# Carrying 28 chunks of dense nodes in two prefix-sum stages instead of in blocks 3 and 4 of a graph network

## The chip, the cores and the metric

The kernel runs on one core of a Trainium2 chip. The metric is the device time of the whole kernel in microseconds (us). The kernel before took 10026.6 us, the median of three runs (9991.01 to 10040.15).

## The reference, cut to what matters

Four graph networks run one after the other over 100,000 nodes of 64 features and 25,000 edges. Each one's output is added to its input and the sum is normalised per node:

```python
x = _layernorm(x + _L0_gnn_ref(x, edge_index, W1, b1, W2, b2, pool_w))      # 6 blocks of 2 layers, top-k pooling
x = _layernorm(x + _L1_gnn_ref(x, edge_index))                              # two segment sums
x = _layernorm(x + _L2_gnn_ref(x, edge_attr_64, ..., edge_index))           # two layers, sums of edge attributes
x = _layernorm(x + _L3_gnn_ref(x, edge_weight, src, dst, 100000))
# one layer of the first network:
agg = segment_sum(x[src], dst);  x = x + relu([x, agg] @ W1 + b1) @ W2 + b2
```

Between the blocks, pooling and unpooling set dropped nodes to zero. A node that no edge points to has `agg = 0` in every layer, so its layers depend on nothing but itself.

## The kernel before

Features lie on the 128 partitions (two groups of 64), nodes or edges on the columns, 512 to a chunk. There are two kinds of work.

**Edge rows.** The ends of the edges, 49 chunks in `X`, seven bodies of seven chunks (`BODIES`, `UN`). A layer gathers sums from a table in HBM with indirect DMAs on POOL (`gather`, L384), transposes them on TensorE (`turn`, L399, or L397 where only one half of the rows is wanted), multiplies (L417, L418, L426), and then makes the prefix sums for the next layer: a scan on DVE (`sums_dve`, L327), four transposes (`sums_pe`, L347), a copy on ACT (`sums_act`, L358 or L361) and a store of the table.

**Dense chunks.** All nodes as if without messages, 98 chunks of 1024 nodes in HBM. From block 2 on, one chunk goes through the eight layers that are left in one go, a *chain* of eight steps: a product (`chain_pe_1`, L553), a relu on ACT (`chain_act`, L559), a product (`chain_pe_2`, L564) and an addition on DVE (`chain_dve`, L572), each waiting for the one before. After steps 3 and 5 a mask is applied (L577). A chain begins with L547 (load times factor) and ends with a store (L583). SyncE fetches the next chunk (`chain_sp`) and the mask's rows (`chain_kinds_sp`).

A body of blocks 2 to 5 interleaves seven edge chunks with eight chain steps; each engine's order is written out by hand in `body`, and engines meet by semaphores alone. In blocks 2 to 4 a body carries two chains (`chains(b)` is `(0, 1)`; they use the banks pDH, pDY and pSC, pSE), which takes 84 chunks in 42 bodies; in block 5 it carries one, 14 chunks in 14 bodies. The results of the chains are read again only in the dense stage after barrier 13.

After the six blocks come barrier 8, the first normalisation (`edge_norm` with `Q_RES1`), barrier 9, and then two stages of seven bodies with nothing but prefix sums: **L1A** (gather table 0, transpose a half, scan, store table 1) and **ATTR** (load the edges' attributes, transpose, scan, scale on ACT, store). Per chunk, `turned_sums` on TensorE and `sums_dve`, `sums_act`, `sums_sp` on the others:

```python
def turned_sums(G, S, kk, u):
    turn(pe, G, kk, u, half=True)
    sums_pe(pe, sums(S), kk, u)
```

The bank pGA of `turn` is single: the next `turn` waits until the scan has read it. Behind ATTR, SyncE copies the attribute half of a table within HBM (L1012) before the second normalisation (`Q_L1B`) can have its rows.

Of the kernel before, what the change touches and what calls it, by code (L numbers as in the profile page):

```python
# [26 lines left out]
BF16 = mybir.dt.bfloat16  # L27
# [13 lines left out]
UN = 7  # L41
# [18 lines left out]
def build(nc, x, src, dst, edge_attr, edge_weight, w1, b1, w2, b2, pool_w, r_w1, r_b1, r_w2, r_b2, out):  # L60
    with ExitStack() as ctx:
# [9 lines left out]
        def dram(name, shape, dt=F32):  # L71
# [67 lines left out]
                  for n in range(2))  # L139
# [5 lines left out]
        CW = CHAIN[:, 0:STEPS * (2 * P + 2)].rearrange("p (l n) -> p l n", l=STEPS)
        CIN, CFAC, CX, COUT = (CHAIN[:, STEPS * (2 * P + 2) + k * 2 * COLS:STEPS * (2 * P + 2) + (k + 1) * 2 * COLS]
                               .rearrange("p (h n) -> p h n", h=2) for k in range(4))
        CKIND = CHAIN[:, STEPS * (2 * P + 2) + 8 * COLS:STEPS * (2 * P + 2) + 9 * COLS].bitcast(BF16).rearrange("p (h n) -> p h n", h=2)
        assert STEPS * (2 * P + 2) + 9 * COLS <= 2 * UN * COLS
# [101 lines left out]

        M1_ROW, M2_ROW = 3, 5

        RING = {0: "dense", 2: "dense", 4: "dense", S_L1A: "norm", S_R1: "dense", S_R2: "wide", S_FIN: "norm"}

        def sums(S):

# [246 lines left out]
        CH_READY = [1, 2, 3, 4, 6, 7, 9, 10]  # L504
        CH_MASKED = {3: 1.5, 5: 0.5}

        def chains(b):

            return (0,) if isinstance(b, int) and b == BLOCKS - 1 else (0, 1)

        def chain_place(b, m, kk, h):

            n = (b * 2 + m - 4) * BODIES + kk
            chunk = n + 6 * BODIES if isinstance(b, int) and b == BLOCKS - 1 else n * 2 + h
            return n, chunk

        def chain_weights(sp):
            hold(sp, scanned, 5 * ECH + UN)
            sp.dma_start(CW[:, :, 0:P], WEIGHTS[:, 4:LAYERS, 0:P]).then_inc(w_in, 16)
            sp.dma_start(CW[:, :, P:2 * P + 2], WEIGHTS[:, 4:LAYERS, 2 * P:WIDTH]).then_inc(w_in, 16)  # L520
            for h in range(2):
                chain_fetch(sp, h, h)
# [7 lines left out]
        def chain_sp(sp, b, m, kk, h):  # L530

            n, chunk = chain_place(b, m, kk, h)
            hold(sp, d_res[h], CH_DONE + 1 + n * CH_STATES)
            chain_fetch(sp, chunk + len(chains(b)), h)

        def chain_kinds_sp(sp, b, m, kk, h):
            n, chunk = chain_place(b, m, kk, h)
# [5 lines left out]
        def chain_begin(v, b, m, kk, h):  # L543
            n, _ = chain_place(b, m, kk, h)
            v.wait_ge(d_res[h], CH_DONE + n * CH_STATES)
            v.wait_ge(dx_in[h], CH_IN + 48 + n * 48)
# [19 lines left out]
        def chain_dve(v, b, m, kk, h, s):  # L566
            n, _ = chain_place(b, m, kk, h)
            last = s == STEPS - 1
            if last:
                v.wait_ge(dx_out[h], CH_OUT + n * 16)  # L570
            v.wait_ge(dy_ready[h], CH_DONE + s + 1 + n * STEPS)
            nc.vector.scalar_tensor_tensor(out=COUT[:, h, :] if last else CX[:, h, :], in0=PDY[h][:, :], scalar=CW[:, s, 2 * P + 1:2 * P + 2],  # L572
                                           in1=CX[:, h, :], op0=ALU.add, op1=ALU.add).then_inc(d_res[h], 1)
            if s in CH_MASKED:
                v.wait_ge(kinds_in, n * 64 + 64 if len(chains(b)) == 2 else n * 32 + (6 * BODIES * 32 + 32))
# [292 lines left out]
        def _(sp):  # L868
# [117 lines left out]
            hold(sp, dx_out[0], CH_OUT + 16 * 8 * BODIES)
            hold(sp, dx_out[1], CH_OUT + 16 * 6 * BODIES)
            hold(sp, dx_in[0], CH_IN + 48 * (8 * BODIES + 1))
            hold(sp, dx_in[1], CH_IN + 48 * (6 * BODIES + 1))
# [3 lines left out]
            edge_bodies(sp, lambda kk, u: sums_sp(sp, sums(S_L1B), kk, u))  # L993
# [118 lines left out]
        def _(act):  # L1112
# [132 lines left out]
        def _(pe):  # L1245
# [140 lines left out]
            edge_bodies(pe, lambda kk, u: turned_sums(G_L1A, S_L1B, kk, u))  # L1386
            edge_bodies(pe, lambda kk, u: turned_sums(G_ATTR, S_ATTR, kk, u))
# [43 lines left out]
        def _(v):  # L1431
# [330 lines left out]
```

## Time and profile before

| what | us |
|---|---|
| median of three runs | 10026.6 (9991.01 to 10040.15) |
| the profiled execution, its own time | 9981.16 |
| its span, first to last instruction | 9979.4 |
| TensorE busy, share of the span | 6903.7 (69%) |
| VectorE busy | 4567.4 (46%) |
| GpSimd busy | 4423.1 (44%) |
| ScalarE busy | 3098.0 (31%) |
| mean granted TensorE clock | 0.832 |

Shares over the whole span mix stages with different limits, so what a change in one stage is worth has to be read inside that stage: the windows of the trace cut it at the first instruction of each stage, and the timeline shows which wait ends last there. A granted clock of 1.00 is the level of 2.4 GHz, 0.50 that of 1.2 GHz; a mean between them is a mixture in time.

### The profile page before, as it was taken

The numbers are of one execution on the slowest core, as the hardware profiler recorded it, in microseconds if no ns is written. First come the engines' busy times: TensorE is split into PE (matmuls) and PEld (weight loads), VectorE is DVE, ScalarE is ACT, GpSimd is POOL, SyncE is SP. The second block draws the span as 40 slices with busy tenths as digits, with TensorE's granted clock in tenths as the row PEclk, the third lists the DMA queues.
The fourth block names the chain that finished last, engine by engine and source line by source line (L and its number), as shares of the span: only waits on it lengthen the run. The fifth ranks groups of instructions, "written<-read, shape, count | busy, mean of one in ns | idle before, by whom it ended". The sixth has DMA issues, their size and how long they took to land.

```text
span 9979.4 us, 126981 instructions
## 1 busy us (share of the span) xinstructions
PE 6903.7 (69%) x23020; PEld 3386.1 (34%) x23020; DVE 4567.4 (46%) x7130; ACT 3098.0 (31%) x6766; POOL 4423.1 (44%) x5109
## 2 busy tenths in 40 slices
PE   5566666661798913989889898888743256675973
PEld 1122223221343312444344443433331143334662
DVE  6512224217552276657556566643352243107662
ACT  0022222220243401434344344433320123324751
POOL 0255534650444302544546445465325165650556
PEclk9768887895899956999999999989865568986985
DMA  0123325432877406777668767776545488884541
GB/s 17 36 87 105 102 96 88 62 39 62 151 155 118 99 8 133 106 114 137 97 103 133 109 105 122 124 93 77 68 78 59 80 102 117 102 94 138 176 138 43
DMA packets 1468111, 966.46 MB, mean 97 GB/s; under 512 B 1041861, under 2 KB 1169200, under 8 KB 1467738
## 3 DMA queue, kind: packets, MB, share of 16 engines
q0 software_dynamic: 125440, 134.09, 25.3%
q1 hardware_dynamic: 791026, 559.86, 20.2%
q10 hardware_dynamic: 551498, 270.96, 9.3%
q14 instruction: 104, 0.85, 0.0%
q8 instruction: 43, 0.70, 0.0%
HBM read 680.01 MB, written 291.95 MB: 97 GB/s over the span
## 4 chain that ended last, share of the span: by engine, by line
PE 49%; issue 19%; DVE 9%; POOL 6%; another core or an unknown queue 5%; ACT 4%; SPq 3%; DMA 3%; ACTq 2%; DVEq 1%; POOLq 0%
PE pH L417 5%; PE pH L418 4%; PE pY L426 4%; POOL SCR L384 4%; PE pDH L553 4%; PE pDY L564 4%; PE pSE L564 3%; PE pGA L399 2%; PE pSC L553 2%; DVE SA L327 2%; PE pA L347 2%; PE pDY L481 2%; PE pSE L481 2%; PE pDH L473 2%
## 5 line engine op out<-in xcount | busy, mean ns | idle before, releaser
L384 POOL DMA_INDIRECT SCR<-sums,IST x2744 | 2781.3, 1014 | 1221.5 <-issue 953.8
L379 POOL COPY IST<-SUMI 128x4 int32 x784 | 218.9, 279 | 2752.5 <-DMA sums<-SAT 1579.1
L347 PE MATMUL pA<-IDENT,SA 64*128 64x64 f32 x3528 | 470.0, 266 | 788.9 <-DVE SA L327 466.2
L572 DVE SCALAR_TENSOR_TENSOR SCR<-pDY,SCR 128x512 f32<-128x512 f32 x448 | 336.4, 751 | 1156.7 <-PE pDY L564 659.2
L399 PE MATMUL pGA<-IDENT,SCR 128*128 128x128 f32 x2940 | 505.7, 300 | 503.3 <-DMA SCR<-sums,IST 181.2
L432 ACT ACTIVATE sGA<-pGA 128x512 f32<-128x512 f32 x588 | 350.8, 597 | 1424.8 <-PE pGA L399 701.6
L417 PE MATMUL pH<-X,WED 128*128 x1176 | 659.6, 644 | 101.2 <-issue 57.7
L347 PEld LDWEIGHTS pA<-IDENT,SA 64*128 64x128 f32 x3528 | 343.6, 166 | 1109.8 <-issue 1109.8
L443 DVE SCALAR_TENSOR_TENSOR X<-pY,WED,X 128x512 f32 x588 | 440.5, 749 | 607.6 <-PE pY L426 383.3
L399 PEld LDWEIGHTS pGA<-IDENT,SCR 128*128 128x128 f32 x2940 | 391.1, 155 | 874.3 <-issue 870.8
L426 PE MATMUL pY<-sH,WED 128*128 128x512 f32 x1176 | 630.1, 618 | 53.1 <-ACT sH L438 28.8
L418 PE MATMUL pH<-sGA,WED 128*128 128x512 f32 x1176 | 624.7, 614 | 0.0
L438 ACT ACTIVATE sH<-pH,WED 128x512 f32<-128x512 f32 x588 | 404.2, 687 | 600.7 <-PE pH L418 352.5
L327 DVE TENSOR_TENSOR_SCAN SA<-SCR,SA,X 64x512 f32<-64x512 bf16 x343 | 437.5, 1275 | 321.0 <-ACT X L1205 134.7
L492 DVE SCALAR_TENSOR_TENSOR SCR<-pDY,WDD,SCR 128x512 f32<-128x512 f32 x196 | 147.2, 751 | 892.2 <-PE pDY L481 446.6
L553 PE MATMUL pDH<-SCR 128*128 128x512 f32 x896 | 516.6, 660 | 39.0 <-DVE SCR L547 28.5
L327 DVE TENSOR_TENSOR_SCAN SA<-SK,SA,ZT 64x512 f32<-64x512 bf16 x392 | 500.4, 1276 | 87.7 <-DVE ZT L319 65.4
L564 PE MATMUL pDY<-sDH,SCR 128*128 128x512 f32 x896 | 472.7, 609 | 74.8 <-ACT sDH L559 50.4
L358 ACT ACTIVATE SAT<-pA 128x256 f32<-128x256 f32 x343 | 130.6, 381 | 1146.6 <-PE pA L347 948.3
L384 POOL DMA_INDIRECT SCR<-sums_and_attrs,IST x392 | 392.9, 1002 | 171.9 <-issue 141.9
L384 POOL DMA_INDIRECT SCR<-in_x,IST x392 | 372.7, 951 | 150.9 <-issue 113.6
L361 ACT ACTIVATE SAT<-pA,KEPT 128x64 f32<-128x64 f32 x1372 | 319.2, 315 | 250.6 <-PE pA L347 171.9
(273 smaller groups left out, 12237.5 us busy)
## 6 DMA issues: line engine op xcount, KB each, us to landing
SCR<-edge_factors SPq DMA_DIRECT2D x980, 128.0 KB
SCR<-dense_and_x_cols SPq DMA_DIRECT2D x394, 256.0 KB, 2.7
dense_and_x_cols<-SCR ACTq DMA_DIRECT2D x392, 256.0 KB
sums<-SAT ACTq DMA_DIRECT2D x735, 128.0 KB
SCR<-sums SPq DMA_DIRECT2D x735, 128.0 KB
SCR<-dense_factors SPq DMA_DIRECT2D x396, 128.0 KB
SCR<-sums,IST POOLq DMA_INDIRECT x2744
SK<-keep_row SPq DMA_DIRECT2D x539, 64.0 KB
```

The source lines that it names most:

```text
L327: nc.vector.tensor_tensor_scan(SA[0:C, SLOT[u], :], factors(p, u)[0][0:C, :], data, SA[0:C, SLOT[u - 1], COLS - 1:COLS], ALU.mult, ALU.add ...
L347: ins = nc.tensor.transpose(pA[:, t * C:(t + 1) * C], SA[0:C, SLOT[u], t * P:(t + 1) * P], IDENT[0:C, 0:C])
L384: pool.indirect_dma_start(dest(u, t), None, table, bass.IndirectOffsetOnAxis(IST[:, u, n, t:t + 1], 0)).then_inc(rows_in[u], 16)
L399: ins = nc.tensor.transpose(pGA[:, t * P:(t + 1) * P], GA[:, u, t, :, :].rearrange("p g f -> p (g f)"), IDENT[:, :])
L417: nc.tensor.matmul(pH[:, :], WE[:, 0, :], X[:, cols(kk, u)], start=True, stop=False)
L418: nc.tensor.matmul(pH[:, :], WE[:, 1, :], sGA[:, :], start=False, stop=True).then_inc(eh_ready, 1)
L426: nc.tensor.matmul(pY[:, :], WE[:, 2, :], sH[:, :], start=True, stop=True).then_inc(ey_ready, 1)
L438: nc.scalar.activation(sH[:, :], pH[:, :], ACT.Relu, bias=BE[:, 0:1]).then_inc(eh_relu, 1)
L443: nc.vector.scalar_tensor_tensor(out=X[:, cols(kk, u)], in0=pY[:, :], scalar=BE[:, 1:2], in1=X[:, cols(kk, u)], op0=ALU.add, op1=ALU.add). ...
L481: nc.tensor.matmul(PDY[half][:, :], WD[:, half, 2, :], SDH[half][:, :], start=True, stop=True).then_inc(dy_ready[half], 1)
L553: nc.tensor.matmul(PDH[h][:, :], CW[:, s, 0:P], CX[:, h, :], start=True, stop=True).then_inc(dh_ready[h], 1)
L564: nc.tensor.matmul(PDY[h][:, :], CW[:, s, P:2 * P], SDH[h][:, :], start=True, stop=True).then_inc(dy_ready[h], 1)
```

## The change

Bodies of block 2 carry two chains as before. Bodies of blocks 3, 4 and 5 carry one (42 chunks). The 28 chunks that are left ride two at a time in the 14 bodies of stages L1A and ATTR. Block 2 becomes straight code of its own ahead of the loop over blocks 3 and 4. The chains' weights move to the other end of their buffer, so that they outlast the first normalisation, which uses the front of it; the first chunks of the second batch are fetched anew behind barrier 9.

```diff
         def chains(b):
-            return (0,) if isinstance(b, int) and b == BLOCKS - 1 else (0, 1)
+            return (0, 1) if isinstance(b, str) or isinstance(b, int) and b == 2 else (0,)
...
             summed(4)
-            with eng.Fori(2, BLOCKS - 1) as b:
+            layers(2, (True, True))
+            with eng.Fori(3, BLOCKS - 1) as b:
                 layers(b, (True, True))
...
+            for h, carried in enumerate((8 * BODIES, 2 * BODIES)):
+                chain_fetch(sp, carried + CH_FIRST[h], h)
+            def chain_part(b, kk, u, more=True):
+                if u in (0, 1):
+                    chain_kinds_sp(sp, b, 0, kk, u)
+                if u in (5, 6) and more:
+                    chain_sp(sp, b, 0, kk, u - 5)
+            def l1a_sp(kk, u):
+                chain_part("L1A", kk, u)
+                sums_sp(sp, sums(S_L1B), kk, u)
...
             def attr(kk, u, rest):
+                chain_part("ATTR", kk, u, not isinstance(kk, int))
                 sums_sp(sp, sums(S_ATTR), kk, u)
...
-            edge_bodies(act, lambda kk, u: sums_act(act, sums(S_L1B), kk, u, TAB[1]))
+            def carried(b, S, table, factor=None):
+                with act.Fori(0, BODIES) as kk:
+                    for u in range(UN + 1):
+                        for h in chains(b):
+                            chain_act(act, b, 0, kk, h, u)
+                        if u < UN:
+                            sums_act(act, sums(S), kk, u, table, factor=factor)
+                    for h in chains(b):
+                        chain_store(act, b, 0, kk, h)
...
-            def turned_sums(G, S, kk, u):
-                turn(pe, G, kk, u, half=True)
-                sums_pe(pe, sums(S), kk, u)
+            def turned_sums(b, G, S):
+                with pe.Fori(0, BODIES) as kk:
+                    turn(pe, G, kk, 0, half=True)
+                    for u in range(UN + 1):
+                        for h in chains(b):
+                            chain_pe_1(pe, b, 0, kk, h, u)
+                        for h in chains(b):
+                            chain_pe_2(pe, b, 0, kk, h, u)
+                        if u + 1 < UN:
+                            turn(pe, G, kk, u + 1, half=True)
+                        if u < UN:
+                            sums_pe(pe, sums(S), kk, u)
+            turned_sums("L1A", G_L1A, S_L1B)
+            turned_sums("ATTR", G_ATTR, S_ATTR)
+            for h in range(2):
+                hold(pe, d_relu[h], CH_DONE + STEPS * CH_BODIES[h])
+                hold(pe, d_res[h], CH_DONE + CH_STATES * CH_BODIES[h])
...
+            def carried(b, S, G):
+                with v.Fori(0, BODIES) as kk:
+                    for h in chains(b):
+                        chain_begin(v, b, 0, kk, h)
+                    for u in range(UN + 1):
+                        if u < UN:
+                            sums_dve(v, sums(S), kk, u, G=G)
+                        for h in chains(b):
+                            chain_dve(v, b, 0, kk, h, u)
```

The order of TensorE in one step of a body of blocks 3 and 4 (pDH and pSC are the first products of the two chains, pDY and pSE the second ones, pH and pY the edge chunk's). Before:

```order
L551 REGISTER_ALU
L553 MATMUL pDH<-SCR 128x512
L553 MATMUL pSC<-SCR 128x512
L415 REGISTER_ALU
L417 ISA
L417 MATMUL pH<-X,WED 128x512
L418 MATMUL pH<-sGA,WED 128x512
L563 REGISTER_ALU
L564 MATMUL pDY<-sDH,SCR 128x512
L564 MATMUL pSE<-sDH,SCR 128x512
L424 REGISTER_ALU
L426 MATMUL pY<-sH,WED 128x512
```

and in the changed kernel (L569 and L580 are the lines of the two chain products there):

```order
L567 REGISTER_ALU
L569 MATMUL pDH<-SCR 128x512
L415 REGISTER_ALU
L417 ISA
L417 MATMUL pH<-X,WED 128x512
L418 MATMUL pH<-sGA,WED 128x512
L579 REGISTER_ALU
L580 MATMUL pDY<-sDH,SCR 128x512
L424 REGISTER_ALU
L426 MATMUL pY<-sH,WED 128x512
```

One product of each pair has gone, and nothing else moved. The order of TensorE in one chunk of stage L1A or ATTR (pGA the turned rows, pA the turned sums), before:

```order
L749 ISA
L224 ISA
L397 MATMUL pGA<-IDENT,SCR 64x128 x4
L344 REGISTER_ALU
L347 MATMUL pA<-IDENT,SA 128x64 x4
```

and in the changed kernel:

```order
L567 REGISTER_ALU
L569 MATMUL pDH<-SCR 128x512
L567 REGISTER_ALU
L569 MATMUL pSC<-SCR 128x512
L579 REGISTER_ALU
L580 MATMUL pDY<-sDH,SCR 128x512
L579 REGISTER_ALU
L580 MATMUL pSE<-sDH,SCR 128x512
L224 REGISTER_ALU
L397 MATMUL pGA<-IDENT,SCR 64x128 x4
L344 REGISTER_ALU
L347 MATMUL pA<-IDENT,SA 128x64 x4
```

The four chain products stand ahead of the pair, and the turning of the next chunk stands ahead of the sums of this one.

## Rows read from the trace of the kernel before

**Rows 1.** Windows by stage: us, busy of PE, PEld, DVE, ACT, POOL, clock, DMA, GB/s.
```profile
4745.00:5172.40 427.40, 386.12 (x1134) 177.21 (x1134) 243.03 (x301) 176.41 (x405) 208.87 (x245) 0.96 0.63 98
5172.40:5602.80 430.40, 383.31 (x1134) 177.66 (x1134) 276.73 (x350) 177.85 (x409) 234.58 (x245) 0.96 0.77 127
5602.80:6023.10 420.30, 381.35 (x1134) 177.23 (x1134) 243.07 (x302) 176.41 (x406) 211.47 (x245) 0.97 0.67 100
6023.10:6443.70 420.60, 380.08 (x1134) 175.00 (x1134) 276.85 (x351) 176.94 (x407) 234.62 (x245) 0.98 0.77 130
6443.70:6833.00 389.30, 316.95 (x910) 134.36 (x910) 188.46 (x225) 143.57 (x351) 214.25 (x245) 0.90 0.73 92
6833.00:7175.20 342.20, 280.46 (x714) 113.93 (x714) 92.34 (x126) 101.66 (x157) 199.43 (x245) 0.94 0.63 57
7404.00:7707.30 303.30, 82.43 (x396) 51.09 (x396) 62.30 (x49) 18.82 (x49) 196.11 (x244) 0.50 0.57 54
7707.30:7866.00 158.70, 79.66 (x384) 49.64 (x384) 61.03 (x48) 44.62 (x192) 14.17 (x19) 0.50 0.46 102
```

**Rows 2.** Windows by body: one with two chains, then block 5, layer 0.
```profile
4157.80:4213.30 55.50, 53.36 (x163) 24.94 (x162) 34.68 (x43) 25.12 (x59) 30.42 (x35) 1.00 0.64 107
6443.70:6514.90 71.20, 46.42 (x132) 19.80 (x133) 26.96 (x33) 20.29 (x50) 47.64 (x55) 0.84 0.88 90
6514.90:6588.50 73.60, 52.12 (x134) 21.80 (x132) 26.85 (x32) 20.91 (x52) 42.17 (x51) 0.80 0.84 76
6588.50:6640.20 51.70, 44.72 (x130) 18.75 (x129) 26.94 (x32) 20.33 (x50) 30.21 (x35) 0.93 0.75 97
6640.20:6691.90 51.70, 46.04 (x134) 19.39 (x132) 26.99 (x33) 20.75 (x52) 30.76 (x35) 0.91 0.63 97
6691.90:6736.50 44.60, 41.15 (x131) 17.79 (x130) 26.94 (x33) 20.39 (x51) 31.17 (x34) 1.00 0.73 109
6736.50:6786.60 50.10, 43.03 (x130) 18.57 (x130) 26.86 (x32) 20.37 (x51) 32.30 (x37) 0.96 0.80 105
6786.60:6833.00 46.40, 43.47 (x129) 18.26 (x127) 26.93 (x33) 20.54 (x51) 0.00 (x0) 0.93 0.32 81
```

**Rows 3.** Timeline of the eighth step of a two-chain body: start, us, engine, line.
```profile
4207.85 1.12 PE L553 MATMUL pDH<-SCR 128*128 128x512 f32 x2
...
4208.07 0.93 ACT L361 ACTIVATE SAT<-pA,KEPT 128x64 f32<-128x64 f32 x4 [2.40 <-issue]
...
4209.72 0.69 ACT L559 ACTIVATE sDH<-pDH,SCR 128x512 f32<-128x512 f32 x1 [0.72 <-ACT SAT L361]
...
4210.46 1.12 PE L564 MATMUL pDY<-sDH,SCR 128*128 128x512 f32 x2 [0.63 <-ACT sDH L559]
...
4211.42 1.02 PE L564 MATMUL pSE<-sDH,SCR 128*128 128x512 f32 x2
...
4212.38 0.46 PE L347 MATMUL pA<-IDENT,SA 64*128 64x64 f32 x4
...
4212.55 0.75 DVE L572 SCALAR_TENSOR_TENSOR SCR<-pSE,SCR 128x512 f32<-128x512 f32 x1 [0.17 <-PE pSE L564]
...
4212.76 0.66 PE L399 MATMUL pGA<-IDENT,SCR 128*128 128x128 f32 x4
...
4214.17 0.69 PE L553 MATMUL pDH<-SCR 128*128 128x512 f32 x1 [0.75 <-DVE SCR L547]
```

**Rows 4.** One line: the masking operation of a chain.
```profile
L577 DVE SCALAR_TENSOR_TENSOR SCR<-SCR x196: 691/693/754, 3960.9 to 7165.4; 128x512 f32<-128x512 bf16 x196
```

**Rows 5.** Groups by line in stage L1A, POOL: busy, mean ns | idle before.
```profile
L384 POOL DMA_INDIRECT SCR<-sums,IST x196 | 186.7, 953 | 86.6 <-issue 75.7 <-POOL IST L379 9.7 <-remote 1.2
...
L379 POOL COPY IST<-SUMI 128x4 int32 x48 | 9.4, 196 | 3.1 <-remote 2.9
```

**Rows 6.** Chain that ended last, inside stage ATTR, by line.
```profile
by line: DVE SA L327 39.2%; PE pGA L397 31.5%; PE pA L347 20.6%; issue 7.7%; DVEq L326 1.0%; DVEq L325 0.1%
```

**Rows 7.** Chain that ended last, just behind stage ATTR: start, us, what.
```profile
7873.15 123.23 SPq L1012
```

More of the change, by code:

```diff
@@ L144, in build @@
         CHAIN = SCR[:, RINGS:RINGS + 2 * UN * COLS]
[L145 to L149, printed above, removed]
+        CW_AT = 2 * UN * COLS - STEPS * (2 * P + 2)
+        CW = CHAIN[:, CW_AT:2 * UN * COLS].rearrange("p (l n) -> p l n", l=STEPS)
+        CIN, CFAC, CX, COUT = (CHAIN[:, k * 2 * COLS:(k + 1) * 2 * COLS].rearrange("p (h n) -> p h n", h=2) for k in range(4))
+        CKIND = CHAIN[:, 8 * COLS:9 * COLS].bitcast(BF16).rearrange("p (h n) -> p h n", h=2)
+        assert 9 * COLS <= CW_AT and UN * COLS <= CW_AT
         SA = sb("SA", [P, 3, COLS])
@@ L252, in build @@
         M1_ROW, M2_ROW = 3, 5
-        RING = {0: "dense", 2: "dense", 4: "dense", S_L1A: "norm", S_R1: "dense", S_R2: "wide", S_FIN: "norm"}
+        RING = {0: "dense", 2: "dense", 4: "dense", S_L1A: "norm", S_R1: None, S_R2: "wide", S_FIN: "norm"}
         def sums(S):
@@ L505, in build, with chain_loads, kinds_before @@
         CH_MASKED = {3: 1.5, 5: 0.5}
+        CH_FIRST = (4 * BODIES, 0)
+        CH_BODIES = (10 * BODIES, 4 * BODIES)
         def chains(b):
-            return (0,) if isinstance(b, int) and b == BLOCKS - 1 else (0, 1)
+            return (0, 1) if isinstance(b, str) or isinstance(b, int) and b == 2 else (0,)
         def chain_place(b, m, kk, h):
-            n = (b * 2 + m - 4) * BODIES + kk
-            chunk = n + 6 * BODIES if isinstance(b, int) and b == BLOCKS - 1 else n * 2 + h
-            return n, chunk
+            if isinstance(b, str):
+                n = kk + (8 if h == 0 else 2) * BODIES + (BODIES if b == "ATTR" else 0)
+            else:
+                n = (b * 2 + m - 4) * BODIES + kk
+            return n, n + CH_FIRST[h]
+        def chain_loads(b, m, kk, h):
+            n, _ = chain_place(b, m, kk, h)
+            return n + 2 if isinstance(b, str) else n + 1
+        def kinds_before(b, m, kk):
+            n, _ = chain_place(b, m, kk, 0)
+            if isinstance(b, str):
+                return n * 4 + 4 - 6 * BODIES * 2
+            return n * 4 + 4 if len(chains(b)) == 2 else n * 2 + 2 + 2 * BODIES * 2
         def chain_weights(sp):
@@ L521, in chain_weights @@
             for h in range(2):
-                chain_fetch(sp, h, h)
+                chain_fetch(sp, CH_FIRST[h], h)
         def chain_fetch(sp, chunk, h):
@@ L533, in chain_sp @@
             hold(sp, d_res[h], CH_DONE + 1 + n * CH_STATES)
-            chain_fetch(sp, chunk + len(chains(b)), h)
+            chain_fetch(sp, chunk + 1, h)
         def chain_kinds_sp(sp, b, m, kk, h):
@@ L545, in chain_begin @@
             v.wait_ge(d_res[h], CH_DONE + n * CH_STATES)
-            v.wait_ge(dx_in[h], CH_IN + 48 + n * 48)
+            v.wait_ge(dx_in[h], CH_IN + chain_loads(b, m, kk, h) * 48)
             nc.vector.tensor_tensor(CX[:, h, :], CIN[:, h, :], CFAC[:, h, :], ALU.mult).then_inc(d_res[h], 1)
@@ L574, in chain_dve @@
             if s in CH_MASKED:
-                v.wait_ge(kinds_in, n * 64 + 64 if len(chains(b)) == 2 else n * 32 + (6 * BODIES * 32 + 32))
+                v.wait_ge(kinds_in, kinds_before(b, m, kk) * 16)
                 v.wait_ge(d_res[h], CH_DONE + CH_READY[s + 1] - 1 + n * CH_STATES)
@@ L984, in _ @@
             unet(sp, summed_sp, layer_start, body, top_k, 4)
[L986 to L989, printed above, removed]
+            for h, carried in enumerate((8 * BODIES, 2 * BODIES)):
+                hold(sp, dx_out[h], CH_OUT + 16 * carried)
+                hold(sp, dx_in[h], CH_IN + 48 * (carried + 1))
             barrier(sp, 8)
@@ L992, in _ @@
             barrier(sp, 9)
-            edge_bodies(sp, lambda kk, u: sums_sp(sp, sums(S_L1B), kk, u))
+            for h, carried in enumerate((8 * BODIES, 2 * BODIES)):
+                chain_fetch(sp, carried + CH_FIRST[h], h)
[7 more added lines that the diff above has]
+                sums_sp(sp, sums(S_L1B), kk, u)
+            edge_bodies(sp, l1a_sp)
             def attr(kk, u, rest):
+                chain_part("ATTR", kk, u, not isinstance(kk, int))
                 sums_sp(sp, sums(S_ATTR), kk, u)
@@ L1015, in _ @@
             hold(sp, x_saved, 16 * 2 * ECH)
+            for h in range(2):
+                hold(sp, dx_out[h], CH_OUT + 16 * CH_BODIES[h])
             sp.wait_ge(attrs_copied, 32)
@@ L1186, in _ @@
             barrier(act, 9)
-            edge_bodies(act, lambda kk, u: sums_act(act, sums(S_L1B), kk, u, TAB[1]))
-            edge_bodies(act, lambda kk, u: sums_act(act, sums(S_ATTR), kk, u, TABW[0][:, C:2 * C], factor=FACI))
+            def carried(b, S, table, factor=None):
[7 more added lines that the diff above has]
+                        chain_store(act, b, 0, kk, h)
+            carried("L1A", S_L1B, TAB[1])
+            carried("ATTR", S_ATTR, TABW[0][:, C:2 * C], FACI)
             def save_again(kk, u, c):
@@ L1381, in _ @@
             barrier(pe, 9)
-            def turned_sums(G, S, kk, u):
-                turn(pe, G, kk, u, half=True)
-                sums_pe(pe, sums(S), kk, u)
-            edge_bodies(pe, lambda kk, u: turned_sums(G_L1A, S_L1B, kk, u))
-            edge_bodies(pe, lambda kk, u: turned_sums(G_ATTR, S_ATTR, kk, u))
+            def turned_sums(b, G, S):
[12 more added lines that the diff above has]
+            turned_sums("ATTR", G_ATTR, S_ATTR)
+            for h in range(2):
+                hold(pe, d_relu[h], CH_DONE + STEPS * CH_BODIES[h])
+                hold(pe, d_res[h], CH_DONE + CH_STATES * CH_BODIES[h])
             edge_norm("pe", pe, Q_L1B, first=lambda kk, u, c: turn(pe, G_L1B, kk, u),
@@ L1701, in _ @@
             barrier(v, 9)
-            edge_bodies(v, lambda kk, u: sums_dve(v, sums(S_L1B), kk, u, G=G_L1A))
-            edge_bodies(v, lambda kk, u: sums_dve(v, sums(S_ATTR), kk, u, G=G_ATTR))
+            def carried(b, S, G):
[7 more added lines that the diff above has]
+                            chain_dve(v, b, 0, kk, h, u)
+            carried("L1A", S_L1B, G_L1A)
+            carried("ATTR", S_ATTR, G_ATTR)
             def add_turned(G, Q, Z, kk, u, c):
```

## The prediction

> **What bounds the kernel now.** I read the windows by stage first. The four stages that lose a chain (blocks 3 and 4, two layers each) take 427.4, 430.4, 420.3 and 420.6 us; block 5, layer 0, which has the same edge work with one chain, takes 389.3; L1A takes 303.3 and ATTR 158.7 [rows 1]. Next the windows by body. In a settled two-chain body TensorE is busy 53.36 of 55.50 us at a granted clock of 1.00, the level of 2.4 GHz: it is the bound, and POOL (30.42) and VectorE (34.68) are beside it. With one chain the seven bodies take 71.2, 73.6, 51.7, 51.7, 44.6, 50.1 and 46.4 us [rows 2]. The first two wait for gathers and are as long as with two chains; the other five are near TensorE's time, but their clock is between 0.91 and 1.00.
>
> In the two sum stages TensorE is busy 82.43 of 303.3 and 79.66 of 158.7 us, at the lower clock of 1.2 GHz throughout (0.50) [rows 1]. L1A is paced by POOL: gathers, index copies and the idle issue time before them make 186.7 + 86.6 + 9.4 + 3.1 = 285.8 us for 49 chunks, 5.83 per chunk [rows 5]. ATTR gathers nothing of its own. Its chain of waits goes in a circle: scan 39.2%, transposes L397 31.5%, transposes L347 20.6% [rows 6]. No engine is full there, but a loop of dependences is, of 158.7 / 49 = 3.24 us a chunk. So the free time that the change fills in ATTR belongs to engines, not to the loop.
>
> **What is removed.** 28 bodies of blocks 3 and 4 drop one chain: 32 matmul instructions on TensorE each, and its relus, additions, loads and store. The nearest row is the one-chain stage itself, 389.3 us. A second layer also loads and applies two rows of factors per chunk, which in the two-chain stages made 430.4 - 427.4 = 3.0 us and 0.3; its DMA share is 0.77 against 0.63 to 0.67 [rows 1], and a shorter body has less time for that, so I take 6 us for each of the two second layers. The stages together are 1698.7 us, and the new ones 4 x 389.3 + 12 = 1569.2: **130 us less**. Upper end: all five settled bodies at 44.6, the one at full clock, make 71.2 + 73.6 + 5 x 44.6 = 367.8 us a stage and 227 us in all. Below that POOL stands, with 7 x 5.83 = 40.8 us a body [rows 5]. Lower end: no gain, if the gathers hold each body; fewer instructions give no reason for a loss.
>
> **What is added to ATTR.** The eighth step of a two-chain body has no edge products, and is nearly the new body's step: four chain products, eight transposes, four copies on ScalarE. Its first product starts at 4207.85. ScalarE is still copying sums (0.93), so the first relu starts at 4209.72, the second products at 4210.46 and 4211.42, the sums' transposes at 4212.38, the turning at 4212.76 for 0.66, and TensorE is free at about 4213.3: 5.4 us. The next body's first product starts at 4214.17, since the second addition (4212.55, 0.75) and the two beginning multiplications come first: 6.3 us for a step that ends a body [rows 3]. That body's clock was 1.00 [rows 2]. So a body is 7 x 5.4 + 6.3 = 44.1. At two steps each chain has a mask of 0.693 us [rows 4], four in all; the first delays the other chain's addition, which TensorE mostly has work to cover, so I count 0.3 a step. ScalarE's two store issues cost about 0.3. Sum: 45.0 us a body. The last step of the last body delays only engines, not the table: behind ATTR SyncE needs 123.23 us for issuing one copy [rows 7], so 6.3 us are covered there, and without that cover they would show. ATTR is then 7 x 45.0 - 6.3 = 309 us, **150 more**. The scan of 1.27 us lies under the chains now.
>
> Lower end: TensorE without waits. A pair of matmuls starts 0.96 us after the one before [rows 3], so 8 x 4 x 0.96 + 7 x (0.46 + 0.66) = 38.6 a body, 270 us, 111 more. Upper end: the same at the lower clock, 77 a body, 540 us, 381 more. I take the measured step, which ran at 1.00.
>
> **What is added to L1A.** The copy on ScalarE is one instruction instead of four there, so a step is about 4.9 us and a body 41.5: 7 x 41.5 + 8 for the first gather = 299. POOL alone needs 285.8. The two are coupled chunk by chunk, since `turn` of the next chunk stands in TensorE's order between the chains' steps: when a gather is late both chains stand still, and chunks that arrive in a heap can no longer be caught up at 3.2 us each. Also the chains' loads and stores meet the gathers. Lower end: nothing, as both are under 303.3. Nearest row above: block 5, layer 1, 342.2 us, gathers with one chain and no scans, 39 more; upper end: layer 0 with scans, 389.3, 86 more [rows 1]. I take **45 more**.
>
> **Edits at nothing.** Block 2 as its own code has the same instructions. The new fetches behind barrier 9 are six issues while POOL's first gather is on its way (8 us). In a sum body SyncE gets ten more issues. Its wait for a mask's buffer at chunk 0 lets the scan's row and the attributes behind it start later, by about one step, but they are wanted two steps after that, at the next body's first turning. If this cover went, ATTR would show a step of 5.4 us a body, 38 in all. TensorE's last waits for the chains stand under the copy's issue.
>
> **Sum.** -130 + 150 + 45 = +65 us. Against the profiled execution's own 9981.16 this is 10046. The median of the runs, 10026.6, stands 45 above it; on the median the forecast is **10092 us**. Its own range is 10030 to 10150.
>
> **Rule and row: the clock.** In the eighth step TensorE is idle for some tenths of a microsecond between the products, and the clock of that body stays 1.00 [rows 2, 3]; of the seven one-chain bodies six show 0.80 to 0.96. The Trainium skill, in "TensorE: Matmul & The Clock Gate", section "HAM oscillation — how this bites in real kernels", says that groups of matmuls with waits between them drop the engine to its lower clock again and again, and that this is paid on top of the waits. By that rule both halves of this change get worse: gaps open in blocks 3 and 4, and the sum stages would swing between the levels. The trace agrees in the one-chain bodies and does not in the eighth step; the sum by the rule is the second rival's.
>
> **Rivals.**
> 1. *Not slower: the one-chain bodies settle at TensorE's time.* If the dips of clock in block 5 were its own, the gain is 227 and the sum -227 + 195 = -32 us: **9994**. The point from which it decides: the change costs nothing when a stage is (1698.7 - 195) / 4 = 375.9 us, settled bodies of 46.2. For it: two of five bodies were at 44.6 and 46.4. Against it: three were at 50 or more. With ATTR at its lower end too it is faster by up to 116. Chance 0.18.
> 2. *The sum stages swing between the two clocks.* At a mean of 0.75 a body is about half way from 45 to 77, 61 us: ATTR +268, L1A +130, sum +268: **10295**. For it: gathers that come late leave TensorE idle in L1A. Against it: the step's row. Chance 0.06.
> 3. *The chains' transfers hold up the gathers of L1A.* The first 14 chunks of block 5 took 144.8 us, 10.3 each [rows 2], at a DMA share of 0.84 to 0.88; L1A now has 0.57 [rows 1]. At that pace L1A is 507, the sum +224: **10251**. The Trainium skill, in "Trainium Kernel Development and Optimization", section "Key Constraints", says that transfers issued from all queues run on the same 16 engines and interleave. By that rule more loads mean later gathers. Chance 0.07.
> 4. *The change does not shorten blocks 3 and 4 as far as one-chain bodies suggest,* because gathers still arrive at 50 us a body and more. With half the gain, about 60, the sum is +135: **10162**. For it: the 50.1 us body has a DMA share of 0.80. Chance 0.12.
>
> **How the numbers follow.** The forecast keeps 0.57. A measurement of this kernel can tell about 0.5%, 50 us, from no change. Of the forecast 0.32 lies over +50, 0.24 within, 0.01 below; rivals 2 to 4 are slower (0.25); of rival 1, 0.06 is faster by more than 50 and 0.12 within. That gives slower 0.57, same 0.36, faster 0.07. The range from 9990 to 10200 holds the forecast, the fourth rival and half of the first; about 0.2 is left out.
>
> **What would show it.** In the new profile: stages of blocks 3 and 4 near 390 us with settled bodies of 45 to 52 and clocks under 1.00; ATTR near 309 us at a clock near 1.00, with bodies of 45; L1A near 348; block 2 and all behind the copy unchanged. The forecast is wrong if ATTR bodies come under 39 or over 52, if a one-chain stage comes under 376, or if L1A grows by more than 90.

## The result, and the profile after

The changed kernel takes 10132.65 us, the median of ten runs (10088.99 to 10148.92); the kernel before took 9996.49 in its ten (9971.4 to 10040.15). The ratio is 1.0123, 95% interval 1.0104 to 1.0143: slower. The profiled execution after has a span of 10089.5 us against 9979.4, 110.1 more, and it is this difference that the stages below account for.

The windows by stage of the kernel after: layers 0 and 1 of block 3, the same of block 4, block 5 layer 0, L1A, ATTR, and the second normalisation from its first scan to its barrier. Columns as in [rows 1].

```profile
4736.20:5113.70 377.50, 316.89 (x915) 134.15 (x913) 190.20 (x227) 144.34 (x354) 217.06 (x245) 0.91 0.71 95
5113.70:5523.90 410.20, 325.16 (x911) 137.95 (x910) 221.29 (x273) 143.56 (x352) 216.46 (x245) 0.88 0.77 118
5523.90:5890.20 366.30, 307.98 (x911) 130.74 (x910) 188.96 (x226) 143.76 (x352) 217.71 (x245) 0.93 0.74 97
5890.20:6283.20 393.00, 313.73 (x911) 133.69 (x910) 221.31 (x273) 143.76 (x351) 222.99 (x245) 0.90 0.82 123
6283.20:6665.80 382.60, 311.63 (x911) 133.14 (x910) 188.98 (x226) 143.42 (x352) 213.32 (x245) 0.91 0.71 93
...
7238.10:7602.00 363.90, 285.59 (x844) 117.21 (x844) 170.29 (x204) 94.94 (x161) 200.08 (x244) 0.92 0.66 83
7602.00:7896.00 294.00, 257.32 (x820) 109.12 (x820) 165.28 (x200) 113.55 (x296) 24.93 (x30) 0.99 0.39 94
8050.50:8426.40 375.90, 199.03 (x904) 163.73 (x902) 159.76 (x230) 107.14 (x327) 158.96 (x194) 0.60 0.51 87
```

The last stage in the kernel before, which [rows 1] does not hold:

```profile
8031.50:8309.50 278.00, 162.99 (x900) 139.92 (x900) 157.04 (x230) 104.41 (x326) 157.52 (x184) 0.68 0.85 112
```

| stage | before | after | difference | forecast |
|---|---|---|---|---|
| blocks 3 and 4 | 1698.7 | 1547.0 | -151.7 | -130 |
| L1A | 303.3 | 363.9 | +60.6 | +45 |
| ATTR | 158.7 | 294.0 | +135.3 | +150 |
| second normalisation | 278.0 | 375.9 | +97.9 | 0 |
| all the rest (110.1 less the four) | | | -32.0 | 0 |

Three terms of the forecast are there, each within 22 us, and together they make +44. The fourth was not in it. The rest has two parts. Stages without an edit differ between two executions: block 5, layer 0, was 389.3 and is 382.6 here. And the stretch between ATTR and the second normalisation is 154.5 us instead of 165.5.

Windows by body of the kernel after: five of block 3, layer 0, then three of L1A and one of ATTR.

```profile
4741.10:4806.70 65.60, 45.83 (x134) 20.23 (x134) 26.95 (x33) 20.65 (x52) 44.10 (x52) 0.84 0.78 93
4806.70:4876.40 69.70, 51.29 (x132) 20.66 (x130) 26.93 (x32) 20.65 (x51) 45.96 (x53) 0.85 0.92 85
4876.40:4927.70 51.30, 44.34 (x129) 18.77 (x129) 27.06 (x33) 20.21 (x50) 31.34 (x35) 0.93 0.73 99
...
5026.60:5073.00 46.40, 44.38 (x134) 18.97 (x132) 26.93 (x32) 20.67 (x52) 29.94 (x32) 0.93 0.69 107
5073.00:5117.50 44.50, 40.78 (x128) 17.39 (x126) 26.88 (x32) 20.41 (x51) 3.22 (x3) 1.00 0.40 87
7299.00:7368.20 69.20, 45.08 (x120) 18.05 (x120) 24.58 (x31) 13.57 (x23) 43.19 (x53) 0.85 0.72 67
7415.30:7464.50 49.20, 40.07 (x120) 16.54 (x120) 24.19 (x30) 13.58 (x23) 28.54 (x35) 0.93 0.61 84
7563.20:7602.00 38.80, 37.29 (x120) 15.80 (x120) 24.06 (x31) 13.69 (x23) 0.00 (x0) 1.00 0.29 84
7687.30:7730.00 42.70, 37.56 (x120) 15.91 (x120) 24.13 (x31) 16.83 (x44) 0.00 (x0) 1.00 0.36 97
```

In block 3 the picture is that of [rows 2]: two bodies of 65.6 and 69.7 us behind late gathers, then bodies down to 44.50 where the clock is 1.00, and 46.4 to 51.3 at 0.93. A body of ATTR takes 42.70 us, TensorE is busy for 37.56 of it at a clock of 1.00. The bodies of L1A hold the same chain work and the same transposes. Where gathers run beside them they take 47.1 to 69.2 us (two are shown); the last one, with no gather left on POOL, takes 38.80 at a clock of 1.00.

One step of ATTR in the timeline of TensorE, kernel after (start, us, engine, line; L569 and L580 are the chain's two products, L397 and L347 the transposes):

```profile
7692.85 1.12 PE L569 MATMUL pDH<-SCR 128*128 128x512 f32 x2
...
7695.47 1.12 PE L580 MATMUL pDY<-sDH,SCR 128*128 128x512 f32 x2 [0.64 <-ACT sDH L575]
...
7697.29 0.60 PE L397 MATMUL pGA<-IDENT,SCR 128*64 128x128 f32 x4
7697.82 0.46 PE L347 MATMUL pA<-IDENT,SA 64*128 64x64 f32 x4
7698.21 0.70 PE L569 MATMUL pDH<-SCR 128*128 128x512 f32 x1
```

From 7692.85 to 7698.21 is 5.36 us; the prediction had read 5.4 from the eighth step of [rows 3]. Ahead of the second products TensorE is idle for 0.64 us and waits for the first relu on ScalarE.

**What the forecast left out.** The change has a line that the cut in the section on the change does not show, and that the sum did not price:

```diff
-        RING = {0: "dense", 2: "dense", 4: "dense", S_L1A: "norm", S_R1: "dense", S_R2: "wide", S_FIN: "norm"}
+        RING = {0: "dense", 2: "dense", 4: "dense", S_L1A: "norm", S_R1: None, S_R2: "wide", S_FIN: "norm"}
```

It tells where SyncE puts the scan's row of keep factors, and with that how early it may load it (`sums_sp`: `scanned, ... + (1 if p["ring"] else UN - 1)`). S_R1 is the scan of the second normalisation. Its rows had seven places in the buffer that now holds the chains; with `None` they have the small ring of two or three, and SyncE waits before each load for the scan of two chunks earlier. The waits of SyncE in that stage (who waited for whom: us in total, times, longest), kernel after and then before:

```profile
SPq L225 <- DVE SA L327: 310.1, 46, 19.6
```

```profile
SPq L225 <- DVE SA L327: 79.4, 17, 9.2
```

Behind each of these waits stand the edge rows of the table that TensorE turns next (`own_rows`), on the same queue. So TensorE waits too, which it did not before in that place:

```profile
PE pGA L399 <- DMA SCR<-sums: 144.5, 36, 7.6
```

The chain of waits there goes round, kernel after (start, us, what): turning, addition, scan, at whose end SyncE's wait is over, SyncE's load of the keep row (L293), its load of the table's rows (L717 is the loop, L389 the load), their landing, turning.

```profile
8239.38 1.10 PE pGA L399 x4
...
8240.81 0.70 DVE QT L1771
...
8241.83 1.29 DVE SA L327
...
8243.69 0.13 SPq L293
...
8244.19 0.23 SPq L717
...
8245.19 2.42 DMA SCR<-sums
...
8247.99 1.09 PE pGA L399 x4
```

### The profile page after: what moved, and what is told of

It reads as the page before. It is cut to its first block, busy times and chain, and to the rows that moved or that the text cites. A ratio compares the mean times of both kernels' runs of the same rounds, so it can differ in the third digit from the quotient of the medians.

```text
span 10089.5 us, 127734 instructions
## 1 busy us (share of the span) xinstructions
PE 7036.2 (70%) x23020; PEld 3360.4 (33%) x23020; DVE 4571.9 (45%) x7130; ACT 3113.4 (31%) x6766; POOL 4403.2 (44%) x5109
## 4 chain that ended last, share of the span: by engine, by line
PE 46%; issue 20%; DVE 8%; POOL 6%; another core or an unknown queue 5%; ACT 4%; DMA 4%; SPq 3%; ACTq 2%; DVEq 1%; POOLq 0%
PE pH L417 5%; PE pDY L580 4%; PE pY L426 4%; PE pH L418 4%; POOL SCR L384 4%; PE pDH L569 4%; PE pGA L399 3%; PE pDY L481 2%; PE pA L347 2%; PE pSE L580 2%; PE pSE L481 2%; DVE SA L327 2%; DMA SCR<-sums 1%; PE pDH L473 1%
## 5 line engine op out<-in xcount | busy, mean ns | idle before, releaser
L588 DVE SCALAR_TENSOR_TENSOR SCR<-pDY,SCR 128x512 f32<-128x512 f32 x560 | 420.4, 751 | 1486.7 <-PE pDY L580 901.3
L347 PE MATMUL pA<-IDENT,SA 64*128 64x64 f32 x3528 | 464.0, 263 | 432.5 <-DVE SA L327 257.4
L580 PE MATMUL pDY<-sDH,SCR 128*128 128x512 f32 x1120 | 623.8, 640 | 187.7 <-ACT sDH L575 143.6
L417 PE MATMUL pH<-X,WED 128*128 x1176 | 683.2, 665 | 97.3 <-ACT sGA L432 52.9
L426 PE MATMUL pY<-sH,WED 128*128 128x512 f32 x1176 | 652.8, 637 | 65.2 <-ACT sH L438 41.7
L569 PE MATMUL pDH<-SCR 128*128 128x512 f32 x1120 | 667.2, 679 | 43.0 <-DVE SCR L563 28.5
L347 PEld LDWEIGHTS pA<-IDENT,SA 64*128 64x128 f32 x3528 | 336.1, 162 | 750.5 <-issue 750.5
L575 ACT ACTIVATE sDH<-pDH,SCR 128x512 f32<-128x512 f32 x560 | 384.7, 687 | 441.8 <-ACT SAT L361 145.5
L327 DVE TENSOR_TENSOR_SCAN SA<-SCR,SA,X 64x512 f32<-64x512 bf16 x294 | 375.0, 1276 | 302.4 <-ACT X L1246 107.3
```

Source lines behind the costliest of these rows:

```text
L327: nc.vector.tensor_tensor_scan(SA[0:C, SLOT[u], :], factors(p, u)[0][0:C, :], data, SA[0:C, SLOT[u - 1], COLS - 1:COLS], ALU.mult, ALU.add ...
L347: ins = nc.tensor.transpose(pA[:, t * C:(t + 1) * C], SA[0:C, SLOT[u], t * P:(t + 1) * P], IDENT[0:C, 0:C])
L417: nc.tensor.matmul(pH[:, :], WE[:, 0, :], X[:, cols(kk, u)], start=True, stop=False)
L426: nc.tensor.matmul(pY[:, :], WE[:, 2, :], sH[:, :], start=True, stop=True).then_inc(ey_ready, 1)
L569: nc.tensor.matmul(PDH[h][:, :], CW[:, s, 0:P], CX[:, h, :], start=True, stop=True).then_inc(dh_ready[h], 1)
L580: nc.tensor.matmul(PDY[h][:, :], CW[:, s, P:2 * P], SDH[h][:, :], start=True, stop=True).then_inc(dy_ready[h], 1)
```

## The experiments

Runs that went to the chip together share the runs of the kernel before; that kernel's median was 10121.51 us beside e1 to e4, 10111.2 beside e5 to e8, 10081.16 beside e9 and e10. So ratios are compared across groups. Stages are compared within one; where they are not, L1A and ATTR with chains repeat from group to group: 380.1 and 292.2 us in e1, 382.6 us of L1A in e6, 292.4 us of ATTR in e8.

**e1 and e2: the ring put back, and the ring alone.** e1 is the kernel after with

```diff
-S_R1: None
+S_R1: "dense"
...
+            for h in range(2):
+                hold(sp, dx_out[h], CH_OUT + 16 * CH_BODIES[h])
             pipeline(sp, BODIES, (0, ... own_rows(sp, G_L1B, ...)), (3, ... sums_sp(sp, sums(S_R1), kk, u)))
-            for h in range(2):
-                hold(sp, dx_out[h], CH_OUT + 16 * CH_BODIES[h])
```

so that the chains' last stores have left the buffer before the rows come. 

> The changed kernel with the ring of keep rows of the second normalisation put back (S_R1 dense instead of none), and SyncE's wait for the last chain stores moved ahead of that stage, where it stands under the issue of the copy. Theory: the change gave that stage a ring of three slots, so SyncE waits for each scan with the rows of the tables queued behind it; that made 98 of the 110 us between the two profiles (376 us from the first scan to the barrier instead of 278). Then the stage comes back to about 280 us and the ratio to the kernel before falls from 1.012 to between 1.001 and 1.006. Rival: the stage is longer because of what the chains leave behind in ATTR (gathers later and spread out, a different clock); then it stays near 376 us and the ratio near 1.012.

e2 is the kernel before with `S_R1: None` and nothing else. 

> The kernel before with only the ring of S_R1 changed (none instead of dense), no chain moved. Theory: this alone makes the second normalisation 90 to 100 us longer, ratio 1.008 to 1.011. Rival (the chains cause it): no change, ratio 1.000.

e1: 10184.93 us, ratio 1.0055, 1.0037 to 1.0073. e2: 10215.29 us, ratio 1.0073, 1.0045 to 1.0100. Windows of L1A, ATTR and the second normalisation in e1:

```profile
7374.40:7754.50 380.10, 298.81 (x845) 121.36 (x846) 171.37 (x205) 95.06 (x161) 201.71 (x245) 0.87 0.67 80
7754.50:8046.70 292.20, 256.53 (x818) 108.38 (x816) 163.26 (x198) 113.35 (x296) 24.47 (x30) 0.99 0.41 94
8211.50:8502.20 290.70, 159.20 (x900) 137.19 (x900) 157.14 (x230) 104.86 (x326) 155.19 (x184) 0.71 0.88 108
```

and in e2:

```profile
7478.30:7794.80 316.50, 83.01 (x396) 51.21 (x396) 62.32 (x50) 18.82 (x49) 196.33 (x245) 0.50 0.86 51
7794.80:7957.00 162.20, 79.75 (x384) 49.57 (x384) 61.04 (x48) 44.62 (x192) 16.21 (x21) 0.50 0.49 100
8114.80:8497.60 382.80, 200.23 (x900) 165.01 (x900) 159.70 (x230) 106.80 (x326) 161.26 (x194) 0.62 0.54 85
```

The last stage is 290.7 us with the ring of seven and 382.8 with the small one, with the chains in e1 and without them in e2. So the ring costs some 92 us, whoever carries the chains, and the rival (the chains' leftovers) falls. The ratio of e2 came out a little under the 1.008 expected, with an interval that reaches over it. The stage of e1 missed its 280 us by 11. e1, the change without the ring's cost, is what the forecast had summed: +65 us, a ratio of 1.0065, and it measured 1.0055.

**e3: the chains in L1A alone.** Blocks 2 and 3 carry two chains, 4 and 5 one, L1A two, ATTR none:

```diff
-            return (0, 1) if isinstance(b, str) or isinstance(b, int) and b == 2 else (0,)
+            return (0,) if isinstance(b, int) and b >= 4 else (0, 1)
...
-            turned_sums("ATTR", G_ATTR, S_ATTR)
+            edge_bodies(pe, lambda kk, u: plain_sums(G_ATTR, S_ATTR, kk, u))
```

> Chains ride in L1A alone: blocks 2 and 3 carry two chains, blocks 4 and 5 one, L1A two, ATTR none; dense ring as in e1. Theory (the two stages have different prices: L1A is paced by POOL and costs 61 us for 14 chunks, ATTR is a bare loop of dependences and costs 135): L1A near 364 us, ATTR back to 159, block 4 about 82 us less than before, sum -20, ratio 0.996 to 1.000. Rival (a chunk costs the same wherever it rides, 196 us for 28, so 98 for 14): ratio 1.001 to 1.004.

10110.52 us, ratio 0.9989, 0.9974 to 1.0003. The two layers of block 4, then L1A in e3:

```profile
5634.00:6016.50 382.50, 316.42 (x916) 133.11 (x914) 190.06 (x227) 144.05 (x352) 212.78 (x245) 0.91 0.77 94
6016.50:6421.40 404.90, 312.61 (x912) 132.67 (x910) 221.66 (x273) 143.41 (x352) 222.28 (x245) 0.91 0.82 120
7380.20:7761.20 381.00, 290.77 (x844) 118.80 (x844) 170.05 (x204) 94.62 (x161) 198.92 (x245) 0.89 0.66 78
```

Block 4 in e2, where it still has two chains, on the same chip:

```profile
5645.20:6066.60 421.40, 380.75 (x1135) 175.52 (x1134) 243.93 (x303) 176.80 (x407) 211.39 (x245) 0.98 0.69 100
6066.60:6509.80 443.20, 382.83 (x1135) 177.44 (x1134) 276.22 (x350) 177.32 (x407) 228.75 (x245) 0.95 0.77 124
```

Block 4 saves 421.4 + 443.2 - 382.5 - 404.9 = 77.2 us; L1A costs 381.0 - 316.5 = 64.5 against e2's. The stages do have prices of their own: 14 chunks gain 77 where they leave and cost 64 in L1A or 130 in ATTR (292.2 in e1 against 162.2 in e2). By the stages they just pay in L1A, and in ATTR they don't; the ratio of e3, whose interval reaches 1.0003, is not clear of no change.

**e4 and e8: why L1A grows.** Without chains L1A took 303.3 us before, and the prediction gave the chains alone about 299; together they take over 360. e4 is e1 with the chains of the sum stages moving 64 of their 512 columns:

```diff
-                sp.dma_start(CIN[:, h, :], XALL[bass.ds(chunk, 1), :, :]...)
+                sp.dma_start(CIN[:, h, 0:64], XALL[bass.ds(chunk, 1), :, 0:64]...)
```

(factors, masks' rows and stores in the same way). 

> e1, but the chains in L1A and ATTR load and store 64 of their 512 columns (the rest of those chunks is left out), while all their instructions on TensorE, ScalarE and VectorE stay. Theory (late gathers and chains stop each other, chunk by chunk): L1A stays between 345 and 370 us, ATTR at 294. Rival (the chains' transfers hold up the gathers): L1A falls to between 305 and 325 us, ATTR at 294 as well, since it has no gathers.

e8 is e1 with half of the gathers of L1A:

```diff
-                for t in range(TPC):
+                for t in range(TPC // 2 if isinstance(G, int) and G == G_L1A else TPC):
                     pool.indirect_dma_start(dest(u, t), None, table, ...)
```

> e1 with two of the four gathers of each chunk of L1A left out (older rows stand in their place), so POOL needs about half its 285.8 us there; the chains are whole. Theory (neither gathers nor chains alone make L1A long, but both, as each late chunk stops two chains): L1A falls to what the chains need alone, 299 us by the prediction's sum, between 295 and 320. Rival (a chain step in L1A is itself longer than the 4.9 us that I took): L1A stays over 340 us.

L1A in e4:

```profile
7335.90:7709.70 373.80, 292.01 (x845) 119.32 (x846) 171.59 (x205) 95.04 (x161) 200.60 (x245) 0.89 0.53 51
```

and in e8:

```profile
7368.60:7649.80 281.20, 263.71 (x845) 111.45 (x846) 170.00 (x206) 95.72 (x161) 108.37 (x147) 0.98 0.51 97
```

e4's 373.8 us is 6 under e1's 380.1, with one execution of each: the transfers' bytes are at most a tenth of the 64 us. Their number, which e4 leaves as it was, is not tested. The ranges that I had named for either theory were too low for this chip, where e1 has 380 and not 364, so only the comparison with e1 counts. e8's L1A is 281.2 us, shorter than e2's 316.5 with all gathers and no chains (312.6 in e5, beside e8), with the clock at 0.98 instead of 0.87. With all gathers and the chains the stage is as long beside e8 as in e1, here in e6 (e3 with one store more in ATTR):

```profile
7409.70:7792.30 382.60, 295.25 (x844) 119.60 (x844) 170.15 (x204) 94.75 (x161) 199.45 (x245) 0.88 0.56 78
```

So the chains with half of the gathers take 281, all gathers without chains 316, and both together 380. Neither alone makes the stage that long: it takes the two together. With as many matmul instructions TensorE is busy for 263.71 us in e8 and for 298.81 in e1, so some 35 of the 99 us between them go with the lower clock, and the rest is waiting.

How the gathers bring this about stays open. That TensorE stands still at late gathers, as the theory has it, is not what the waits show. In L1A of e1 TensorE waits for a gather once, for the first; the longest wait of ScalarE in total is one whose releaser the profile can't name ("remote"):

```profile
PE pGA L397 <- DMA SCR<-sums,IST: 12.2, 1, 12.2
...
ACT SAT L358 <- remote: 73.6, 13, 9.0
```

In the chain that ended last there, waits without a named releaser make 21.5% in e1 and 26.0% in e4. ScalarE has none in e8. The prediction's time for the chains alone was too long: e8's value is under its range (295 to 320), as the last body of L1A in the kernel after, 38.80 us, is under the prediction's 41.5.

**e5, e6 and e7: without the copy.** The 123 us of [rows 7], in which SyncE stands in an issue and of the other engines only POOL works, for 8.75 us, are the free time behind ATTR. The issue is not that of the copy itself: SyncE issues the 6272.2 KB in 0.93 us (L1040 in the kernel after), and stands in the next instruction, a copy of one row of 0.2 KB. In these three kernels ScalarE stores each chunk of ATTR to both tables, and the large copy goes; that of the row stays:

```diff
             act.dma_start(table[cols(kk, u), :]..., SAT[:, u, :, :]).then_inc(tab_out[u], 16)
+            if isinstance(S, int) and S == S_ATTR:
+                act.dma_start(TABW[1][cols(kk, u), C:2 * C]..., SAT[:, u, :, :]).then_inc(tab_out[u], 16)
...
-            sp.dma_start(TABW[1][:, C:2 * C], TABW[0][:, C:2 * C]).then_inc(attrs_copied, 16)
```

e5 is the kernel before with this. 

> The kernel before, with SyncE's copy of the attributes from one table to the other taken out: ScalarE stores each chunk of ATTR to both tables instead. Theory: nothing runs beside the 123 us that this copy takes to issue, so they go: from the last scan of ATTR to the first of the second normalisation about 40 us instead of 165, ratio 0.987 to 0.990. Rival: the gathers of the next stage take the copy's place as the bound, so that this stage grows by what is won in front of it: ratio 0.995 or more.

e6 is e3 with this. 

> e3 (chains in L1A alone) with the two stores instead of the copy. Theory: both gains add, -10 for e3 and -120 for the copy, ratio 0.985 to 0.989, the fastest of all. Rival: as for the two stores in the kernel before.

e7 is e1 with this. 

> e1 (chains in L1A and ATTR, dense ring) with the two stores instead of the copy. In ATTR ScalarE has about 2.7 us of work in a step of 5.36, so a second issue of 0.4 us hides. Theory: ratio 0.992 to 0.996, slower than the same with chains in L1A alone by 0.6%, which is what the chains in ATTR cost. Rival (with POOL's gathers begun during the longer last body of ATTR, this order gains more from it): equal to e6 within 0.3%.

e5: 9987.43 us, ratio 0.9876 (0.9848 to 0.9904). e6: 9987.91 us, 0.9890 (0.9861 to 0.9919). e7: 10094.0 us, 0.9978 (0.9960 to 0.9996). From the last scan of ATTR to the first of the next stage, e5:

```profile
7966.30:8017.70 51.40, 17.68 (x81) 15.33 (x82) 10.12 (x17) 5.67 (x14) 32.01 (x41) 0.57 0.91 77
```

51.40 us instead of the 165 that went by before, and the whole kernel is 124 us faster, so the large copy, with SyncE's queue behind it, was a stall of the whole kernel, and the next stage did not take the gain back. e6, expected to be the fastest of all, is not faster than e5; the intervals overlap, and the 10 us of e3 don't show. e7 missed its range: ATTR took 318.6 us there instead of 292. ScalarE in one step of ATTR, e7:

```profile
7803.94 0.93 ACT L362 ACTIVATE SAT<-pA,FACI 128x64 f32<-128x64 f32 x4 [2.44 <-PE pA L347]
7805.04 0.38 ACTq L366 DMA_DIRECT2D sums_and_attrs<-SAT  x1
7805.51 0.47 ACTq L368 DMA_DIRECT2D sums_and_attrs<-SAT  x1
7806.15 0.69 ACT L578 ACTIVATE sDH<-pDH,SCR 128x512 f32<-128x512 f32 x1 [1.29 <-issue]
```

Copy of four pieces, issue 0.38, issue 0.47, and only then the first relu: the issue that I had called hidden stands ahead of the chain in ScalarE's order. A step is 5.9 us instead of 5.36.

**e9 and e10: the stores behind the relus.** In ScalarE's order the store of a chunk moves behind the relus of the next chain step, in e9 (from e1) and e10 (from e7):

```diff
                         for h in chains(b):
                             chain_act(act, b, 0, kk, h, u)
+                        if u > 0:
+                            sums_store(act, sums(S), kk, u - 1, table)
                         if u < UN:
-                            sums_act(act, sums(S), kk, u, table, factor=factor)
+                            sums_act(act, sums(S), kk, u, table, factor=factor, store_later=True)
```

> e1, with ScalarE's store of each table chunk in L1A and ATTR issued behind the two relus of the next chain step instead of ahead of them. Theory (in a step of ATTR of 5.36 us ScalarE's copy and store issue stand ahead of the first relu, and TensorE waits about 0.6 us for it): steps of about 4.9, ATTR 292 becomes 265 to 275 us, ratio about 0.3% under e1's 1.0055. Rival (TensorE's own work and the additions on VectorE set the step): ATTR within 5 us of 292.

> e7, with both stores behind the relus of the next step. In e7 ATTR took 318.6 us instead of 292, which I had not expected. Theory (the second issue lengthened the same wait in ScalarE's order, steps of 5.92 instead of 5.36): the second store is free here, ATTR 265 to 280 us, ratio 0.992 to 0.995. Rival (the second store costs bandwidth or something other than order): ATTR stays over 300.

e9: 10114.94 us, ratio 1.0033 (1.0012 to 1.0054). e10: 9997.14 us, 0.9927 (0.9904 to 0.9951). ATTR in e9:

```profile
7707.90:7971.20 263.30, 251.56 (x818) 105.38 (x816) 163.26 (x197) 117.56 (x296) 21.76 (x26) 1.00 0.42 104
```

and in e10:

```profile
7705.70:7974.70 269.00, 253.68 (x818) 105.83 (x816) 163.42 (x198) 118.37 (x301) 24.32 (x30) 0.99 0.52 125
```

263.3 us with one store, just under the range of 265 to 275, and 269.0 with two: the order of ScalarE was the wait in the step, and the second store now costs 6 us instead of 26. Of the 263.3 us TensorE is busy for 251.56, so what is left is nearly its own work. e9 stays slower than the kernel before, so a better order does not save the idea of riding in ATTR.

The fastest versions are e5 and e6; both beat the kernel before by more than 0.8% and the kernel after by more.

## Why the prediction was right or wrong

- **The direction and the range.** Slower was the likeliest case, and the time lies in the range. The direction does not hang on the term that was missed, as e1 without it is still slower (1.0037 to 1.0073). But the size was half: +65 us forecast, +110 between the profiles, 1.0123 on the runs. That the time came as near as 10092 to 10132.65 has some luck in it, as the forecast stood on a median of 10026.6 and the ten runs before have 9996.49. So has the nearness of e1's ratio to the sum, whose three terms missed by -22, +16 and -15 us.
- **Blocks 3 and 4, -130: right in mechanism.** Measured -151.7. The first layers came out at 377.5 and 366.3, under the 389.3 of block 5; in block 3 it was mostly the first two bodies (135.3 against 144.8 us). The second layers, 410.2 and 393.0, cost 27 to 33 more than the first, where I had added 6. On the chip of e2 and e3 block 4 saved 77.2, which is 154 for two blocks. The first rival, free at a mean of 375.9 us a stage, got 386.8: it failed there, as the settled bodies kept their dips of clock. But one of the prediction's own signs of being wrong came, a one-chain stage under 376, with the 366.3. The fourth rival (half the gain) fell.
- **ATTR, +150: right, 15 too many.** The step was 5.36 for 5.4, the body 42.7 for 45.0: the long last step and the masks, added on top of the steps, did not show. The step taken from the trace already held ScalarE's copy and issue ahead of the first relu; e9 shows that this order, and not TensorE, made 29 of the 292 us. The prediction named the copy as what the relu waits for, but did not see that the issue could be moved.
- **L1A, +45: right in sign, mis-sized, the mechanism not shown.** 60.6 between the profiles, 63.6 between e1 and e2. That gathers and chains cost more together than either alone rests on e8 and e2: 281.2 and 316.5 us for the two nearly apart, 380.1 together. That both chains stand still when a gather is late is not in the waits of TensorE, 12.2 us in e1 for the first gather and no other. The third rival, transfers holding up gathers, holds for at most 6 us as far as bytes go (e4). The Trainium skill's rule in "Trainium Kernel Development and Optimization", section "Key Constraints", that all queues share the 16 DMA engines, agrees with that sign; it was not what decided.
- **Edits at nothing: wrong, and this step failed.** The sum said that all behind the copy stays unchanged. The ring of S_R1 added a wait on SyncE with the rows of TensorE's next chunk queued behind it: 97.9 us between the profiles, 92 between e2 and e1, and 0.68 points of the 1.23 in the ratios of after and e1. It was in the diff, and I had priced the queue behind SyncE's new waits in the sum stages but not in the stage after them.
- **The clock.** ATTR ran at 0.99 and the one-chain stages at 0.88 to 0.93, as the rows had it. The rule of "TensorE: Matmul & The Clock Gate", section "HAM oscillation — how this bites in real kernels", in the Trainium skill (waits between groups of matmuls drop the clock) agrees in L1A: 0.87 in e1 with all gathers and waits of TensorE of up to 7.0 us behind the first, 0.98 in e8 with half of them. In ATTR, with TensorE idle for 0.64 us in a step, the trace does not show it, and the second rival fell.
- **The cover.** The last chain step of ATTR did not delay the table: it ran beside the landing of the last store, and 0.23 us of TensorE's work were left under SyncE's issue of 119.79 us. The prediction took that issue for the large copy's own; it is that of the row behind it, which changes nothing in the sum. e5 shows that these 120 us go without the large copy: 1.24% of the run, as much as the whole change cost.

## What to carry to other kernels

A stage whose engines are idle is not free if a loop of dependences or a queue paces it: work put into it brings its own loop and its own time on the engines, and beside gathers the two took longer together than either alone (380.1 us against 316.5 and, with half of the gathers, 281.2). Before moving a buffer's users, list who else lives in it, and for each wait that a smaller ring adds, what stands behind it in that queue. A stretch in which all engines wait for one queue's issue is worth removing before it is worth filling.

## What was not expected of the hardware

SyncE issued the copy of 6272.2 KB within HBM in 0.93 us, and then stood for 119.79 us in the issue of the next copy, 0.2 KB, with its loads behind it (123.23 us in the kernel before, 117.85 in e1, 124.81 in e2). Without the large copy ahead the issue of that row took 0.59 us in e5. The kernel after, then e5 (start, us, queue, line):

```profile
7906.21 0.93 SPq L1040 DMA_DIRECT2D sums_and_attrs<-sums_and_attrs  x1
7907.20 119.79 SPq L1041 DMA_DIRECT2D sums_and_attrs<-sums_and_attrs  x1
```

```profile
7976.26 0.59 SPq L1014 DMA_DIRECT2D sums_and_attrs<-sums_and_attrs  x1
```

During the 119.79 us the DMA engines were 0.24 busy with the large copy.

A store issue on ScalarE of 0.38 to 0.47 us counts like an instruction of that engine when a chain's relu stands behind it: two of them made a step 0.56 us longer than one. The Trainium skill, in "DMA: Bandwidth & Descriptors", section "Issuing engines are not separate DMA queues", says that the sequencer's time to start a DMA is usually small beside the DMA itself. The trace agrees for the large copy, with 0.93 us, and not for the row behind it, with 119.79 us; for that one the measurement decides.
